# Two attention layers: the scaling and shifting of the normalised input on GpSimd instead of ScalarE, the maximum with zero behind the transposition

**Profiler page.** How to read it: one execution, slowest core, us unless ns; L and a number is a source line. 1 busy time by engine, 2 the same in 40 slices (tenths; PEclk the granted TensorE clock), 3 DMA queues, 4 the chain that set the end, 5 groups by cost and what they waited for, 6 DMA issues and landing times.

```text
span 1970.4 us, 50014 instructions
## 1 busy us (share of the span) xinstructions
PE 1893.0 (96%) x18336; PEld 1225.6 (62%) x18336; DVE 1825.2 (93%) x3989; ACT 1680.0 (85%) x4275; POOL 913.9 (46%) x1114
## 2 busy tenths in 40 slices
PE   5999999999999999997999999999999999999998
PEld 3666666666666666664666666666666666666665
DVE  5999999999999999997999999999999999999994
ACT  4899999999999999997887888878887888878885
POOL 6466555556665555552363334334343334334331
PEclk9999999999999999999999999999999999999999
DMA  3788899899898898898787887787787877787774
GB/s 135 193 218 222 228 230 236 231 232 237 224 228 226 229 237 230 229 239 217 206 230 189 219 201 207 202 212 195 203 212 190 219 201 208 201 209 199 202 196 119
DMA packets 104723, 415.92 MB, mean 211 GB/s; under 512 B 27008, under 2 KB 31104, under 8 KB 104480
## 3 DMA queue, kind: packets, MB, share of 16 engines
q1 hardware_dynamic: 77728, 305.24, 64.2%
q0 software_dynamic: 26752, 107.49, 17.1%
HBM read 88.61 MB, written 25.17 MB: 58 GB/s over the span
## 4 chain that ended last, share of the span: by engine, by line
PE 63%; DVE 31%; issue 3%; ACT 2%; DMA 1%; SPq 0%; DVEq 0%; POOL 0%; POOLq 0%
DVE s L408 17%; PE ring L294 15%; PE sc L259 14%; PE out L355 11%; DVE pt L421 11%; PE ring L276 6%; PE ring L323 6%; PE ring L302 5%; PE ring L285 2%; PE ring L325 1%; ACT s L531 1%; PE ring L314 1%; DVE stats L468 1%; DVE nmax L408 1%; DMA room<-in_wq 0%
## 5 line engine op out<-in xcount | busy, mean ns | idle before, releaser
L531 ACT ACTIVATE s<-s,nmax 128x512 f32<-128x512 f32 x1536 | 1095.4, 726 | 135.4 <-DVE nmax L408 132.6
L408 DVE CUSTOM_DVE_ANT_0 s<-sc,bias 128x512 f32<-128x512 f32 x1536 | 968.0, 686 | 55.5 <-PE sc L259 34.7
L421 DVE STREAM_TRANSPOSE pt<-s 128x2048 f32<-128x2048 f32 x285 | 656.8, 2305 | 0.0
L259 PE MATMUL sc<-k,q 32*128 32x512 f32 x3072 | 438.9, 641 | 51.6 <-DVE nmax L408 42.3
L531 ACT ACTIVATION_READ_ACCUMULATOR s<-s,nmax 128x1 f32 x1536 | 311.7, 203 | 0.0
L355 PE MATMUL out<-pk,v 128*32 128x192 f32 x6080 | 286.5, 329 | 0.0
L355 PEld LDWEIGHTS out<-pk,v 128*32 128x32 f32 x6080 | 178.0, 109 | 135.3 <-issue 98.1
L302 PE MATMUL ring<-wv,hT 128*128 128x384 f32 x1152 | 247.8, 352 | 0.0
L294 PE MATMUL ring<-hT,wq 128*128 128x512 f32 x864 | 243.6, 414 | 1.7 <-DVE hT L436 1.7
L294 PE MATMUL ring<-hT,wk 128*128 128x512 f32 x864 | 237.3, 413 | 0.0
L701 POOL TENSOR_TENSOR v<-v,bvx 128x384 f32<-128x384 f32 x64 | 64.7, 1011 | 365.6 <-ACT v L594 365.6
(11 more groups left out here) (93 smaller groups left out, 1895.7 us busy)
## 6 DMA issues: line engine op xcount, KB each, us to landing
pk<-pt SPq DMA_DIRECT2D x1520, 192.0 KB, 4.6
bias<-in_adj POOLq DMA_DIRECT2D x32, 1024.0 KB, 9.3
res<-in_x POOLq DMA_DIRECT2D x16, 768.0 KB, 7.1
x_between<-res POOLq DMA_DIRECT2D x16, 768.0 KB, 5.3
xin<-x_between POOLq DMA_DIRECT2D x16, 768.0 KB, 6.9
res<-x_between POOLq DMA_DIRECT2D x16, 768.0 KB, 5.3
xin<-in_x POOLq DMA_DIRECT2D x15, 768.0 KB, 8.1
out_x<-res POOLq DMA_DIRECT2D x15, 768.0 KB, 3.8
```

Source lines behind the costliest of these rows:

```text
L259: mm = nc.tensor.matmul(m.sc[:, j, :], m.q[rows, s % 2, P * t:P * (t + 1)], m.k[rows, s % 2, :], start=True, stop=True)
L408: nc.vector.tensor_tensor_reduce(out=m.s[:, t % 2, j, :], in0=m.sc[:, j, :], in1=m.bias[g % 2][:, t, :], scale=s_scale[layer], scalar=3.0e ...
L421: nc.vector.transpose(out=to, in_=m.s[:, t % 2].rearrange("p j (i a e) -> p (j i) a e", a=QUADS, e=HD)).then_inc(turned, 1)
L531: nc.scalar.activation(tile, tile, ACT.Exp, bias=m.nmax[s % 2][:, t, j:j + 1], scale=-1.0, accum_out=m.sums[s % 2][:, t, j:j + 1]).then_in ...
```

**Starting point.**

| | before |
|---|---|
| time, median of 3 runs | 1975.98 us (1975.33 to 1977.8) |
| span of the profiled execution | 1970.4 us |
| PE busy | 1893.0 us (96%) |
| DVE busy | 1825.2 us (93%) |
| ScalarE (ACT) busy | 1680.0 us (85%) |
| GpSimd (POOL) busy | 913.9 us (46%) |
| chain that ended last | PE 63%, DVE 31%, issue 3%, ACT 2%, DMA 1% |

**Reference program.**

```
# x: (16, 512, 384), adj: (16, 512, 512), f32; 12 heads of 32
h = max(layernorm(x), 0)                       # (x - mean) / sqrt(var + 1e-5), over the 384 columns
q, k, v = h @ Wq0 + bq0, h @ Wk0 + bk0, h @ Wv0 + bv0
s = q k^T / sqrt(32) + beta * adj              # per head, -9e15 where adj <= 0
x = x + softmax(s) v                           # layer 0
h = max(layernorm(x), 0)
q, k, v = h @ Wq1.T, h @ Wk1.T, h @ Wv1.T + bv1
s = q k^T * 384**-0.5 + 2 * adj                # rows that are all zero give probability zero
x = x + (softmax(s) v) @ Wo.T + bo             # layer 1
```

**Modification.** The pass over `xin` that scales by the reciprocal deviation and adds the shift is issued by GpSimd as a `tensor_scalar` with two per-partition operands, for all passes but the first. The first pass's stays on ScalarE, as Identity instead of Relu. The maximum with zero is taken when the transposed tiles are read from PSUM: ScalarE's copy becomes a ReLU, and DVE's subtraction takes its maximum in place of adding zero. The places, in steps, stay at 7 and 6 ahead; on GpSimd the new work stands behind `rstd` and ahead of the residual's load, the residual's addition and the bias tile of the same step.

```diff
-STATS_STEP, RELU_STEP = (-12, -8), (-7, -6)
+STATS_STEP, NORM_STEP = (-12, -8), (-7, -6)
...
                     nc.vector.scalar_tensor_tensor(out=m.hT[1][:, i, :], in0=frm, scalar=0.0, in1=m.hT[0][:, i, :].bitcast(F32),
-                                                   op0=ALU.add, op1=ALU.subtract).then_inc(done["hT"], 1)
+                                                   op0=ALU.max, op1=ALU.subtract).then_inc(done["hT"], 1)
...
-            def relu(g, tiles):
-                if tiles[0] == 0:
-                    act.wait_ge(rstd_step, 4 * (g + 1))
-                for t in tiles:
-                    nc.scalar.activation(m.xin[:, t, :], m.xin[:, t, :], ACT.Relu, bias=m.nmr[:, t:t + 1],
+            def normalise_first():
+                act.wait_ge(rstd_step, 4)
+                for t in range(NT):
+                    nc.scalar.activation(m.xin[:, t, :], m.xin[:, t, :], ACT.Identity, bias=m.nmr[:, t:t + 1],
                                          scale=m.rstd[:, t:t + 1]).then_inc(h_done, 1)
...
-                    nc.scalar.activation(m.hT[0][:, i, :], frm, ACT.Copy).then_inc(hT_high, 1)
+                    nc.scalar.activation(m.hT[0][:, i, :], frm, ACT.Relu).then_inc(hT_high, 1)
...
-            relu(0, range(NT))
+            normalise_first()
...
-                for half, at in enumerate(RELU_STEP):
-                    ahead = graph_at(g, c, t, at)
-                    if ahead:
-                        relu(ahead, (2 * half, 2 * half + 1))
...
+            def normalise(g, tiles):
+                if tiles[0] == 0:
+                    pool.wait_ge(rstd_step, 4 * (g + 1))
+                for t in tiles:
+                    nc.gpsimd.tensor_scalar(m.xin[:, t, :], m.xin[:, t, :], m.rstd[:, t:t + 1], m.nmr[:, t:t + 1],
+                                            ALU.mult, ALU.add).then_inc(h_done, 1)
...
                 if ahead:
                     rstd(ahead)
+                for half, before in enumerate(NORM_STEP):
+                    ahead = graph_at(g, c, t, before)
+                    if ahead:
+                        normalise(ahead, (2 * half, 2 * half + 1))
```

**Estimate beforehand.** DVE and PE were taken to bound the stretch; 0 to 4 us of gain against up to 14 us of loss from late layer 0 input loads was weighed to +6 us net, 1982 us, range 1970 to 2000 us.

**Outcome.** The edit hardly moved the run time (-0.21%).

The changed kernel takes 1972.61 us (median of 9 runs, 1969.43 to 1974.69) against 1976.39 us (9 runs beside them, 1974.08 to 1978.92): the ratio is 0.9979, with a 95% interval of 0.997 to 0.9987. It is faster by 3.8 us, where 6 us slower was forecast.

A forecast was written before the change was run, and what follows sets the result against it.

The forecast's parts named there:

- GpSimd's price: On GpSimd, each 384-column scaling was put at 1446 ns from the 512-column scale-and-mask's 1928 ns, 5.8 us per graph.
- The whole forecast of a loss: In layer 0, DVE's statistics wait for a late input load: about 1.0 us in some 14 graphs, 14 us at full price.
- the forecast's own sum: Layer 0's next input load slides from 752.58 to about 757.3, lands at 765.4; DVE's statistics want it at 763.64.
- The lower price that the forecast allowed: On GpSimd, a scaling takes 1.0 us like the 384-column additions (1009 ns), and layer 0 loses nothing.
- ScalarE's freed time: 128 operations of 701 ns, 83.2 us, leave ScalarE; little lies on the path, so 0 to 4 us of gain.
- layer 1 would not notice: In layer 1, GpSimd has room for the added 5.8 us per graph.
- the moved maximum is free: At the PSUM reads, the ReLU copy and DVE's maximum should cost what the copy and the addition cost.
- nothing waits behind the scaling: Right after ScalarE's two ReLUs, DVE does not wait for ScalarE's work and the next scores start on time.
- The strongest way to the other side: Operation cheap as the additions, no late load, ring's buffers back sooner: about 1970 us; faster by over 0.2% had chance 0.18.
- the ring's buffers: ScalarE's freed 2.6 us per graph brings these back sooner, part of the case for about 1970 us.

**Why the prediction was wrong.**

**The main cause of the measured 3.8 us.** The kernel is faster in two places, each worth some 1 to 3 us; how the 3.8 us split between them is not settled. In each pass of layer 0 ScalarE no longer does the second half of the scaling right ahead of the step in which the transposed input is copied, and DVE, which needs those copies, comes to its next scores 0.14 us sooner: 56.13 us per pass became 55.99 us, and in the two traces 15 passes differ by 2.19 us. With only that second half of layer 0 on GpSimd a pass took 56.01 us; with everything back on ScalarE and only the maximum moved it took 56.14 us. At the switch of the layers (the last pass of layer 0 and the first of layer 1) GpSimd's four scalings of one input take 3.7 us ahead of the residual's load, so that load no longer goes out some 4 us before the load of layer 1's weight for q, but beside it. The step that waits for the weight took 8.6 to 10.7 us in the four kernels where the load came beside the weight's, and 11.7 to 13.6 us in the six where it came ahead. Holding the load back while ScalarE did all scaling gave 10.10 us; putting it forward while GpSimd did all scaling gave 12.48 us.

**What of this is shown and what is not.** The first part is seen in every trace: 55.99 to 56.01 us per pass where GpSimd has that second half, 56.12 to 56.15 us where it has not. By the sums of the 15 passes it is worth 1.7 us (means of 840.4 and 842.2 us over four and six traces; in two of the six the first pass was 1 us shorter than in all others). The second is 2.6 us in the step that waits for the weight (means 12.53 and 9.93 us), with no overlap among the ten traces, one of each kernel. Over the two passes at the switch less is left: the six traces with the early load have a mean of 132.1 us, from 128.03 to 133.99 us, and the four with the late one 130.5 us, from 129.64 to 131.34 us. This 1.6 us is smaller than the spread among like kernels. Much of that spread goes with TensorE's clock: the kernel before has the highest granted clock from 900 to 980 us, 0.96, and the shortest switch. Among traces with the same granted clock the late load is ahead each time. At 0.89 the early ones took 133.06 to 133.25 us and the late one 131.34 us, at 0.91 it was 130.88 against 129.73 us, and at 0.87 it was 133.99 against 131.33 us: 1.2 to 2.7 us.

The whole times of kernels with one part alone cannot confirm 2 us each: GpSimd for layer 0 alone gave a ratio of 0.9989 and for layer 1 alone 0.9994, with intervals of 0.0009 to each side. Taken together they point the same way. The three kernels with the gain of layer 0 and the early load have a mean ratio of 0.9990, the three with the late load alone 0.9992, the two with neither 0.9997, and the one with both 0.9979. By these ratios that is 2.0, 1.6, 0.6 and 4.1 us under the kernel before, so each part alone stands some 1.0 to 1.4 us below the kernels with neither. A mean of three such ratios is still uncertain by some 0.0005, or 1 us (an estimate from the intervals), so the split between the two stays open. In the two profiled executions themselves the switch even cost 1.7 us, with the granted clock at 0.96 before and 0.91 after, and the opening, up to the first scores, won 1.8 us. Over all ten traces the first scores start between 29.0 and 31.6 us with no order by kernel, so I put the opening down to chance.

**The step that failed: GpSimd's price.** The scaling of 384 columns was priced at 1446 ns, from the scale-and-mask of 512 columns at 1928 ns. It measured 673 ns on average, less than half. The whole forecast of a loss hung on it: 5.8 us more per pass were to delay the next input's load to 1.8 us past DVE's need. Measured, the work is 2.6 us per pass, GpSimd had 2.9 us of idle time ahead of that load, and the load stayed 11.1 us ahead of the statistics, as before. With 2.6 us in place of 5.8 us the forecast's own sum has the load go out 1.4 us later and land at 762.1 us, ahead of the statistics at 763.64 us, and the loss is gone. The lower price that the forecast allowed, that of the additions of 384 columns (1009 ns), was too high as well. A form with one tensor input and two per-partition operands was priced by a form that compares, and by one that reads two tensors. Whether the same delay would have cost time at the dearer price was not tried. Two small things in the sum were off besides: 752.58 + 5.8 - 1.2 is 757.2 us and not 757.3, and 124 operations moved, not 128. The forecast also kept the residual's wait of 1.65 us as it was, while that load landed in 4.9 us instead of 7.1 us once it was issued later, and the wait went.

By the Trainium skill, GPSIMD Engine Reference, section 4.1, GpSimd does elementwise work with one input at roughly the line rate and is about twice as slow as VectorE with two. The rows agree in order: 673 ns for the scaling with one tensor input, 1009 ns for the addition of two tensors with as many columns. The mask's 1928 ns for 512 columns with one input shows that the number of inputs alone does not set it.

**Right: ScalarE's freed time is mostly off the path.** The forecast counted 0 to 4 us of gain from 83 us of freed work. The passes of layer 0 gave some 2 us, and ScalarE's waits for DVE's maxima grew by 66.9 us. Right too was that layer 1 would not notice: 63.31 us per pass in both kernels; and that the moved maximum is free.

**Missed in a smaller way: that nothing waits behind the scaling.** The forecast had the next scores start on time after ScalarE's two scalings. Behind the first half that held. Behind the second it did not: ScalarE ran without a pause into the copies that DVE reads, and the scores of the step behind the transposition came 0.13 us later in each pass than without that half.

**Missing: the order of loads at the one place where a load is waited for.** The forecast looked at the regular pass of layer 0 and asked what a later residual load would delay. It never asked what that load, once later, would leave free. At the switch its later issue is the gain, and no term of the forecast stood for it.

**The strongest way to the other side came true in part.** It was an operation as cheap as the additions, no late load, and ScalarE's freed time bringing back the ring's buffers (those in PSUM that ScalarE and DVE read out) sooner; the time named for it, 1970 us, lies 2.6 us under the measured 1972.61 us. The first two came true. The third is not what the traces show: the gain came from DVE's wait for one copy and from the order of two loads. That the named time is so near is in part luck. Its weight was 0.18, though the rows at hand already put the price between 1009 and 1446 ns, and the measured 673 ns was below both.

**What to carry to other kernels.**

Before an operation is moved to another engine, find its price in its own form: columns, tensor inputs and kind of operand. When no row has that form, the forecast must stay at least as wide as the rows around it. Work taken off an engine pays only where no pause lies between it and the next thing that another engine waits for: of two equal halves here the second alone brought as much as both. And new work on an engine that issues transfers moves those transfers; look for the places where a large load is waited for, and ask what is queued ahead of it.

**What was not expected of the hardware.**

GpSimd's scaling takes 0.65 to 0.68 us nearly everywhere, but 1767 ns for one of the four at the switch, which overlaps DVE's splitting of a weight, an operation with two inputs in SBUF. The four operations of GpSimd and DVE's in the changed kernel:

```profile
895.42 3.71 POOL L681 TENSOR_SCALAR xin<-xin,rstd,nmr 128x384 f32<-128x384 f32 x4
897.10 1.50 DVE L481 SCALAR_TENSOR_TENSOR wv<-room,wv 128x1152 fp32r<-128x1152 f32 x1
```

DVE's took 1.32 us in the kernel before, where GpSimd was idle beside it:

```profile
901.12 1.32 DVE L481 SCALAR_TENSOR_TENSOR wv<-room,wv 128x1152 fp32r<-128x1152 f32 x1
```

Both engines lose: 1.1 us on GpSimd and 0.18 us on DVE. The same was seen in the kernel with GpSimd for that one input alone (1765 and 1502 ns). DVE's scores and transpositions, beside which the other scalings ran, did not lengthen: 686 and 2305 ns on average in both kernels, and 689 and 2305 ns for those that overlap a scaling. The Trainium skill, GPSIMD Engine Reference, section 8, names contention between GpSimd and VectorE's instructions with two SBUF inputs; these rows agree.

TensorE came out of like pauses at different clocks. Two kernels had the same granted clock of 0.86 over the 25 us from 910 us, with TensorE busy for 15.90 and 15.95 us of them. After a pause of 3.5 us near 936 us, with the granted clock at 1.00 (the full 2.4 GHz) over the 8 us from 935 us, the kernel before ran

```profile
935.81 1.14 PE L259 MATMUL sc<-k,q 32*128 32x512 f32 x8 [3.47 <-DVE nmax L408]
936.88 2.36 PE L294 MATMUL ring<-hT,wk 128*128 128x512 f32 x9
```

and the kernel with only the maximum moved, with the granted clock at 0.58 over the same window (mostly the lower level, 1.2 GHz),

```profile
936.33 2.09 PE L263 MATMUL sc<-k,q 32*128 32x512 f32 x8 [3.45 <-DVE nmax L412]
938.35 3.88 PE L298 MATMUL ring<-hT,wk 128*128 128x512 f32 x9
```

That is 2.5 us of matmuls' time between two kernels that differ there in nothing but where the maximum is taken. It is why single traces of this kernel cannot settle a difference of 2 us, while the regular passes, with the granted clock at 1.00, show 0.14 us.
